# Regrouping the tokens of a fused embedding, attention and expert kernel into regular tiles

### What is the reference?

```python
x = patches_of(x)                                   # 64 x 36 x 768
h = concat([cls, x @ W_lin.T + b_lin]) + position_embeddings   # 64 x 37 x 256
h = concat([h, txt], axis=1)                        # 64 x 69 x 256
n = layernorm(h)
cq, ckv = LN(n @ W_dq), LN(n @ W_dkv)               # 64 wide each
Q = cq @ W_uq; K, V = split(ckv @ W_ukv)            # 16 heads of 16
scores = tril(Q K^T / 4); scores[scores == 0] = -inf
h = h + (softmax(scores) @ V) @ W_o.T
n = layernorm(h)
p, idx = softmax(top2(n @ gate_w.T))
h = h + sum_e p_e * (silu(n @ w1_e.T) * (n @ w2_e.T)) @ w3_e.T
```

### Which lines change?

Every image is now cut into three groups: its first 5 positions (class token and four patches), the next 32 patches and the 32 text tokens. A tile holds one group of several images: 16 tiles of 4x32 patches, 16 of 4x32 text tokens, 3 "head" tiles of 25x5, 25x5 and 14x5 rows, again 35 in all. The head tiles carry patches too, so 19 tiles are embedded where it was 18, and the class token enters as an additive row of `offset_tiled`. Each tile is written to `c_t` by one ScalarE instruction, the write of `x_t` comes ahead of it in a step, attention writes `o_t` in tile order (two instructions per image), the output stage reads `o_t` directly, the routing constants are made on GpSimd in the output stage, and the waits for the stores of that stage move from its end to the point ahead of the first gather.

```diff
+def tokens_of(t):
+    if t < BODY_TILES:
+        return t * (P // BODY), P // BODY, HEAD_ROWS, BODY
+    if t < 2 * BODY_TILES:
+        return (t - BODY_TILES) * (P // BODY), P // BODY, 1 + IMG, TXT
+    b = (t - 2 * BODY_TILES) * SPLIT
+    return b, min(SPLIT, BATCH - b), 0, HEAD_ROWS
...
+    WITH_PATCH = [HEADS_AT, *range(BODY_TILES // 2), HEADS_AT + 1, *range(BODY_TILES // 2, BODY_TILES), HEADS_AT + 2]
+    ORDER = []
+    for i, t in enumerate(WITH_PATCH):
+        if i < BODY_TILES:
+            ORDER.append(BODY_TILES + i)
+        ORDER.append(t)
...
 # first stage, GpSimd
-            pool.wait_ge(bias_in, 16)
-            for f in range(PHASES):
-                if f in (0, 2):
-                    pool.wait_ge(base_in[f // 2], 16)
-                pool.tensor_tensor(base_sb[:, f, :], base_sb[:, f, :], bias_sb[:, :], ALU.add).then_inc(base_ready, 1)
+            pool.wait_ge(base_in, 32)
+            pool.tensor_tensor(base_sb[:, :, :], base_sb[:, :, :], offset_sb[:, :, :], ALU.add).then_inc(base_ready, 1)
...
 # first stage, ScalarE
+                if active(0):
+                    act.wait_ge(xt_done, s + 1)
+                    after(act, z_done, s - 1)
+                    act.activation(x_t[s % 2][:, :, :], ps_xt[s % 2], ACT.Copy).then_inc(xt_copied, 1)
                 if active(5):
                     n = s - 5
+                    b, many, first, length = tokens_of(ORDER[n])
                     act.wait_ge(ct_done, n + 1)
                     by_batch = c_t[:, 0:TOKENS].rearrange("p (b s) -> p b s", s=S)
-                    for at, b, many, first, length in stretches(ORDER[n]):
-                        last = act.activation(...)
...
-                if active(0):
-                    act.wait_ge(xt_done, s + 1)
-                    after(act, z_done, s - 1)
-                    act.activation(x_t[s % 2][:, :, :], ps_xt[s % 2], ACT.Copy).then_inc(xt_copied, 1)
+                    act.activation(by_batch[:, b:b + many, first:first + length],
+                                   ps_ct[n % 2][:, 0:many * length].rearrange("p (b s) -> p b s", b=many),
+                                   ACT.Identity, bias=beta_sb[:, 0:1], scale=gamma_sb[:, 0:1]).then_inc(ct_copied, 1)
...
 # attention, ScalarE
-                    act.activation(o_t[:, :, b * S:(b + 1) * S], ps_o[:, :, 0:S], ACT.Copy).then_inc(o_copied, 1)
+                    at = (2 * BODY_TILES + b // SPLIT) * P + b % SPLIT * HEAD_ROWS
+                    act.activation(o_t[:, :, at:at + HEAD_ROWS], ps_o[:, :, 0:HEAD_ROWS], ACT.Copy)
+                    by_kind = o_t[:, :, 0:2 * BODY_TILES * P].rearrange("p u (g b r) -> p u g b r", g=2, r=BODY)
+                    act.activation(by_kind[:, :, :, b, :], ps_o[:, :, HEAD_ROWS:S].rearrange("p u (g r) -> p u g r", g=2),
+                                   ACT.Copy).then_inc(o_copied, 1)
...
 # output stage
-            for n in range(3):
-                sp.wait_ge(h_stored[n], 16 * len(range(n, N, 3)))
-                sp.wait_ge(xn2_stored[n], 16 * len(range(n, N, 3)))
...
+            # GpSimd, ahead of its loop: five iotas, memset of ones, five casts, four affine_selects
...
-                if active(0):
-                    after(act, wo_done, s - 1)
-                    by_batch = o_t[:, :, 0:TOKENS].rearrange("p k (b s) -> p k b s", s=S)
-                    for at, b, many, first, length in stretches(s):
-                        last = act.activation(o_tile[s % 2]..., by_batch..., ACT.Copy)
-                    last.then_inc(o_ready, 1)
...
-                pe.wait_ge(o_ready, t + 1)
+                n = real_rows(t)
...
-                    mm = pe.matmul(ps_wo[t % 4], o_tile[t % 2][:, k, :], w_o_sb[:, k, :], start=(k == 0),
-                                   stop=(k == DK - 1))
+                    mm = pe.matmul(ps_wo[t % 4][0:n, :], o_t[:, k, t * P:t * P + n], w_o_sb[:, k, :], start=(k == 0), stop=(k == DK - 1))
...
 # routing
-            dve.wait_ge(made, 7)
-            link(dve.tensor_copy(tie_rank[:, :], iota_i[:, 0:E]))
-            link(dve.tensor_copy(tile_no[:, :], iota_i[:, E:E + TILES]))
-            link(dve.tensor_copy(place[:, :], place_i[:, :]))
-            link(dve.tensor_copy(token_f[:, :], token_i[:, :]))
-            link(dve.tensor_scalar(trash_row[:, :], iota_i[:, P - 1:P], float(TOKENS + 1), None, ALU.add))
+            dve.wait_ge(made, 15)
...
+            for n in range(3):
+                pool.wait_ge(env["h_stored"][n], 16 * len(range(n, NT, 3)))
+                pool.wait_ge(env["xn2_stored"][n], 16 * len(range(n, NT, 3)))
             for n in range(AHEAD):
                 pool.wait_ge(source_known, n + 1)
                 gather(n)
```

More of the change, by code:

```diff
@@ L29 @@
 TOKENS = BATCH * S
-TOKEN_TILES = -(-TOKENS // P)
+HEAD_ROWS = 5
+BODY = 32
+SPLIT = P // HEAD_ROWS
+BODY_TILES = BATCH * BODY // P
+HEAD_TILES = -(-BATCH // SPLIT)
+TOKEN_TILES = 2 * BODY_TILES + HEAD_TILES
 PADDED = TOKEN_TILES * P
@@ L90, in build @@
         pads_cleared = sem("pads_cleared")
+        before = sb(ctx, "before", [P, P])
+        ones = sb(ctx, "ones", [P, P])
+        real = sb(ctx, "real", [P, HEAD_TILES])
+        tie_rank = sb(ctx, "tie_rank", [P, E])
+        tile_no = sb(ctx, "tile_no", [P, TILES])
+        place = sb(ctx, "place", [P, P])
+        token_f = sb(ctx, "token_f", [P, TOKEN_TILES])
+        trash_row = sb(ctx, "trash_row", [P, 1])
+        made = sem("route_consts")
+        store = sb(ctx, "store", [P, 3 * (ROW + D)])
+        h_out = [store[:, n * ROW:(n + 1) * ROW] for n in range(3)]
+        xn2 = [store[:, 3 * ROW + n * D:3 * ROW + (n + 1) * D] for n in range(3)]
+        h_stored = [sem(f"h_stored{n}") for n in range(3)]
+        xn2_stored = [sem(f"xn2_stored{n}") for n in range(3)]
         until_gate(nc, sb, ps, sem, locals())
@@ L103, in until_gate @@
         zero_rows = sb(ctx, "zero_rows", [P, D])
-        c_t = sb(ctx, "c_t", [P, PADDED])
+        c_t = sb(ctx, "c_t", [P, TOKENS + ROWS])
         rows = sb(ctx, "rows", [P, TOKEN_TILES, ROW])
@@ L150, in row_of, with real_rows @@
     return rows[:, bass.ds(t, 1), 0:D].rearrange("p a d -> p (a d)")
[L153 to L166, removed]
+def tokens_of(t):
[5 more added lines that the diff above has]
+    return b, min(SPLIT, BATCH - b), 0, HEAD_ROWS
+def real_rows(t):
+    b, many, first, length = tokens_of(t)
+    return many * length
 def load_swapped(sp, env, c):
@@ L198, in front @@
         w_lin_sb = env["W3"][:, 0:FK * D].rearrange("p (k d) -> p k d", k=FK)
[L199 to L203, removed]
+        base_sb = env["W3"][:, FK * D:(FK + 2) * D].rearrange("p (f d) -> p f d", f=2)
+        offset_sb = env["W3"][:, (FK + 2) * D:(FK + 4) * D].rearrange("p (f d) -> p f d", f=2)
+        at = (FK + 4) * D
+        wq_heads, wk_heads = (
+            env["W3"][0:DH, at + n * HEADS * PROJ:at + (n + 1) * HEADS * PROJ].rearrange("p (h c) -> p h c", h=HEADS)
+            for n in range(2))
         w_down_sb = sb(ctx, "w_down_sb", [P, DK, WIDE])
@@ L250, in steps, with with_patch @@
                 body(s, lambda k: 0 <= s - k < N)
-        def is_image(n):
-            return 0 <= n < N and ORDER[n] < IMG_TILES
+        def with_patch(n):
+            return 0 <= n < N and ORDER[n] in PATCH_NO
         def wait_rows(eng, n):
             t = ORDER[n]
[L258 to L261, removed]
-            else:
-                eng.wait_ge(cls_ready, 1)
-                eng.wait_ge(pads_made, 1)
+            if t in PATCH_NO:
+                eng.wait_ge(emb_added, PATCH_NO[t] + 1)
+            else:
+                eng.wait_ge(text_in[PART_OF[t - BODY_TILES]], 16)
         @block.sync
@@ L268, in _ @@
             sp.dma_start(w_lin_sb[:, :, :], env["w_lin"].rearrange("(k p) d -> p k d", p=P)).then_inc(w_lin_in, 16)
-            for m in range(IMG_TILES):
+            for m in range(EMBEDDED):
                 if m >= LOADS:
@@ L301, in _ @@
             pool.memset(zero_rows[:, :], 0.0).then_inc(consts_ready, 1)
[L302 to L305, removed]
+            pool.memset(c_t[:, TOKENS:TOKENS + ROWS], 0.0).then_inc(c_t_cleared, 1)
             for n in range(4):
@@ L337, in _ @@
                 part = slice(sum(PARTS[:q]), sum(PARTS[:q + 1]))
-                act.dma_start(rows[:, IMG_TILES + part.start:IMG_TILES + part.stop, 0:D],
+                act.dma_start(rows[:, BODY_TILES + part.start:BODY_TILES + part.stop, 0:D],
                               texts[:, part, :]).then_inc(text_in[q], 16)
@@ L395, in body @@
             def body(s, active):
-                if is_image(s + 1):
-                    m = ORDER[s + 1]
+                if with_patch(s + 1):
+                    t = ORDER[s + 1]
+                    m = PATCH_NO[t]
                     dve.wait_ge(emb_mm, m + 1)
-                    dve.wait_ge(base_ready, min(m, PHASES - 1) + 1)
-                    dve.tensor_tensor(rows[:, m, 0:D], ps_emb[m % 2], base_sb[:, m % PHASES, :],
+                    dve.wait_ge(base_ready, 1)
```

(80 more changed lines are left out.)

79 lines of the change are left out of this document (27 added, 52 removed).

### What did one profiled run look like?

One profiled execution on the slowest core, in us unless ns is written; L12 is line 12 of the kernel. 1 busy time (PEld: TensorE's weight loads), 2 busy tenths in 40 slices (PEclk: granted clock), 3 DMA queues, 4 the chain that ended last, 5 costly groups with the idle time before them and its releaser, 6 DMA issues. The chain is left out here.

```text
span 936.9 us, 26722 instructions
## 1 busy us (share of the span) xinstructions
PE 842.0 (90%) x9681; PEld 738.1 (79%) x9682; DVE 456.5 (49%) x1644; ACT 535.1 (57%) x1401; POOL 358.4 (38%) x496
## 2 busy tenths in 40 slices
PE   6878689999999999776186999999999999999994
PEld 5767568888888887443086999999999999999994
DVE  3344468988888889465792222222222222222221
ACT  1455558777777777577164554555455545554550
POOL 4323313332223333233172544454444544454442
PEclk9899979999999999799597999999999999999997
DMA  9430022222100000144401233223322232223332
GB/s 290 155 103 3 1 78 74 64 96 62 53 13 13 13 3 4 51 169 169 185 1 29 47 48 54 46 45 46 52 48 45 46 51 49 45 45 50 50 41 23
DMA packets 42253, 57.55 MB, mean 61 GB/s; under 512 B 5329, under 2 KB 35345, under 8 KB 42161
## 3 DMA queue, kind: packets, MB, share of 16 engines
q0 software_dynamic: 14592, 19.93, 13.5%
q1 hardware_dynamic: 23360, 29.56, 9.9%
q10 hardware_dynamic: 4208, 6.83, 2.2%
HBM read 34.81 MB, written 19.20 MB: 58 GB/s over the span
## 5 line engine op out<-in xcount | busy, mean ns | idle before, releaser
L1282 PE MATMUL ps_h<-x_t,w_tile 128*128 128x128 f32 x2432 | 286.4, 277 | 1.7 <-ACT w_tile L1230 1.7
L1282 PEld LDWEIGHTS ps_h<-x_t,w_tile 128*128 128x128 f32 x2432 | 279.9, 194 | 2.1 <-ACT w_tile L1230 2.1
L1058 POOL DMA_INDIRECT out<-y_sb,dest x76 | 120.6, 1587 | 201.0 <-DVE source L1180 155.0
L1186 DVE TENSOR_TENSOR hidden_t<-gated,ps_h 128x512 f32<-128x512 f32 x76 | 52.3, 688 | 258.5 <-PE ps_h L1282 255.0
L1230 ACT ACTIVATE w_tile<-W 128x1024 f32 x152 | 152.3, 1049 | 24.9 <-issue 24.9
L586 POOL TENSOR_TENSOR probs<-probs,inv_sum 128x72 f32<-128x72 f32 (+2 forms) x192 | 77.0, 429 | 186.2 <-DVE inv_sum L769 186.2
L1291 PE MATMUL ps_y<-W,hidden_t 128*128 x608 | 143.7, 380 | 0.0
L1225 ACT ACTIVATE x_t<-ps_xt_moe 128x256 f32<-128x256 f32 x76 | 29.1, 383 | 179.5 <-PE ps_xt_moe L1272 179.5
L1291 PEld LDWEIGHTS ps_y<-W,hidden_t 128*128 128x128 f32 x608 | 110.0, 191 | 11.6
L1029 POOL DMA_INDIRECT x_in<-normed_rows,source x76 | 80.6, 1060 | 36.2 <-issue 22.4
L698 PE MATMUL ps_pt<-ident,probs 128*24 128x128 f32 (+2 forms) x576 | 89.4, 283 | 3.1 <-POOL probs L586 2.2
(11 more groups left out here) (159 smaller groups left out, 1320.6 us busy)
## 6 DMA issues: line engine op xcount, KB each, us to landing
W<-w SPq DMA_DIRECT2D x16, 512.0 KB, 4.8
W<-patches SPq DMA_DIRECT2D x18, 384.0 KB, 10.6
out<-h_out SPq DMA_DIRECT2D x35, 128.0 KB, 1.7
normed_rows<-xn SPq DMA_DIRECT2D x35, 128.0 KB, 1.7
W<-w ACTq DMA_DIRECT2D x8, 512.0 KB, 7.6
c_swap<-c_t SPq DMA_DIRECT2D x32, 69.8 KB, 2.1
rows<-txt ACTq DMA_DIRECT2D x3, 512.0 KB, 16.8
x_in<-normed_rows,source POOLq DMA_INDIRECT x76, 2.9
```

The lines of the kernel that those rows point to most:

```text
L1058: pool.indirect_dma_start(out=out[:, :], out_offset=bass.IndirectOffsetOnAxis(ap=dest[par][:, 0:1], axis=0), in_=y_sb[par][:, :], in_offse ...
L1186: dve.tensor_tensor(hidden_t[1 - par][:, :, :].rearrange("p c t -> p (c t)"), gated[:, :], ps_h[1 - par][:, 1, :], ALU.mult).then_inc(hidd ...
L1282: mm = pe.matmul(ps_h[1 - par][:, half, c * P:(c + 1) * P], w_tile[1 - par][:, k, half * HID + c * P:half * HID + (c + 1) * P], x_t[1 - pa ...
```

### How fast was the old version?

| what | us |
|---|---|
| first stage, to the end of its last write to `c_t` | 0 to 116.2 |
| attention, first matmul to last copy to `o_t` | 116.5 to 385.1 |
| output stage: first to last start of the residual addition (35 tiles) | 388.1 to 441.0 |
| first instruction of the routing | 446.8 |
| first row gather of the expert tiles, end of the span | 495.2, 936.9 |
| busy of TensorE matmul, VectorE, ScalarE, GpSimd | 842.0, 456.5, 535.1, 358.4 |

### What was expected?

TensorE was taken to pace the first stage and attention, and the h_out buffer loop the output stage. 938.0 - 19.2 (first stage) + 1 (attention) - 0.5 (output) - 3.9 (routing) = 915.4, say 916 us, between 908 and 926.

### Faster or slower?

Run time went down by 2.7%.

The changed kernel took 912.24 us in the median of four runs (910.91 to 916.32), against 937.4 us before (935.11 to 942.03). The ratio is 0.9733, with a 95% interval from 0.9684 to 0.9782. The profiled execution took 910.91 us and its span is 909.2 us, so the two spans differ by 27.7 us. That is 2.5 us more than the medians do, since the profiled execution was the fastest of the changed kernel and lay above the median of the kernel before.

A forecast was written before the change was run, and what follows sets the result against it.

The forecast's parts named there:

- The main step: First stage: with x_t copied first and one piece per tile, TensorE's projection wait vanishes, about 17 us gained.
- The wait per pair: First stage: projection's wait for the x_t copy, about 1.0 us for each of 17 pairs, 17 us gained.
- The start of the stage: First stage's start: one addition readies the position rows, estimated gain 3 us.
- The extra embedded tile: First stage: one more embedded tile, twelve matmuls at 39.4/171 us each, 2.8 us lost.
- the drain: End of first stage, where the c_t pieces stand between transposes: estimated gain 2 us.
- The second copy to `o_t`: Attention, ScalarE: most of its 0.29 us hides in the 0.40 us before the next p_t copy; 1 us lost.
- the pace was right: Output stage: stays at 1.5 us per tile because the normalizing write frees h_out; only 0.5 us gained, at its start.
- The routing: Routing's first reduction starts 3.9 us earlier without the wait for the stores, the iotas and the five casts.

### Why was the prediction right?

It said 916 us, with a range from 908 to 926 us, and the kernel took 912.24 us. The main step held; several sizes were off, and part of the agreement is luck, as shown below. The distances below are read from profiled executions, in which the change is worth 27.7 us where the medians give 25.2 us.

**The main cause is the order of two copies on ScalarE in the first stage.** TensorE sets the pace there. Before, its projection waited in every pair of tiles for the copy of `x_t`, which stood on ScalarE behind the write of `c_t` in one to four pieces. With nothing but `x_t` put first, the kernel before took 918.19 us in place of 937.95 us, and a pair took 4.18 us in place of 5.53 us. With nothing but `x_t` put behind again, the changed kernel took 925.04 us, and a pair took 5.05 us. The prediction named this wait and this cause. The order alone leaves 3.4 us of the first stage's gain to the rest of the change (97.97 against 94.57 us). That an instruction which is ready stays behind an earlier one on ScalarE is what the Trainium skill says of it ("PSUM — Partial Sum Buffer", Engine vs sequencer instructions: ScalarE's queue is strictly first in, first out); the trace agrees, as `x_t` of one tile began at 41.78 us, behind the last piece of `c_t`, although its transposes (39.96 us, 0.38 us long) had been done for 1.4 us. Of these, 0.6 us are ScalarE's wait for the input of `c_t`, which even a single piece would have kept, and 0.8 us the three pieces. The paces say the same: a piece is worth 0.24 us (below), and 4.18 + 0.6 + 3 x 0.24 us makes 5.5 us.

**The regular tiles matter only as long as the order is the old one.** A pair took 5.53 us with three pieces ahead of `x_t`, 5.29 us with two and 5.05 us with one, so a piece is worth 0.24 us. With `x_t` first a pair takes 4.18 us with one piece and with one to four. The larger part of the change, the regrouping, thus gave nothing to the steady part of the first stage.

**The wait per pair was sized too small and the pairs were counted too many, and the two cancel.** The prediction took 15.3 us of TensorE's idle time in fifteen pairs, 1.0 us each, and counted 17 pairs, 17 us. The pace of a pair gave back 5.53 - 4.18 = 1.35 us, or 1.1 us in the few pairs with two pieces. The weight loads of the same matmuls had shown 18.9 us, 1.26 us each, which is nearer. But only thirteen pairs gained. In those, from the addition of step 7 to the last one of an embedded tile, the kernel before needs 71.4 us and with `x_t` first 54.3 us: 17.1 us. That this meets the 17 us is luck.

**The start of the stage was worth about 4.5 us and not 3 us.** The stage takes one tile per step; in step 7, when VectorE adds the position rows, the changed kernel stands at 27.35 us, the one before at 34.63 us, and the one before with `x_t` first at 34.52 us. Of these 7.3 us, one embedding is only put off: the new order begins with a text tile and ends with three patch tiles in a row, so the changed kernel has embedded four tiles by then and the kernel before five, and one takes 2.75 us at the full clock. It is ahead by 2.7 us already in step 1 (12.69 against 15.39 us), and by 2.9 us in step 3. The other 4.4 us come between steps 3 and 5. There TensorE waited 1.13 us in the kernel before, until 20.56 us, because the position rows came late: GpSimd could ready them only at 18.82 us, after a load of 896 KB, and in the changed kernel at 11.11 us. For the same matmuls TensorE then took 9.74 us (20.56 to 30.30 us) where the changed kernel took 6.47 us (16.56 to 23.03 us), 3.3 us more. TensorE's granted clock was 0.50 (the 1.2 GHz level) from 24 to 28 us, so that the twelve matmuls of an embedding took 4.07 us; in the changed kernel it stayed at 1.00, and they took 2.75 us. The prediction counted the rows that come sooner and left this term out, although the profile before shows a granted clock of 0.66 from 20 to 30 us.

Whether the short wait brought the clock down in the kernel before is not shown. A longer one does: with the position rows of the changed kernel loaded later, TensorE stood idle for 5.45 us, the clock fell to 0.50 for about seven microseconds and step 7 came 6.5 us later. The Trainium skill ("TensorE: Matmul & The Clock Gate", What's actually happening) says that a gate lets through a share of the clock's pulses according to how busy TensorE has been; the trace agrees, with 0.50 behind the gap of 5.45 us and 1.00 without it.

**The end of the stage came out 1.2 us better than forecast.** The extra embedded tile was put at 2.8 us and the drain at 2 us of gain. Besides the one that was put off, the extra embedding cost 3.2 us (60.3 us for fifteen in the changed kernel from step 7 on, against 54.3 us for thirteen in the kernel before with `x_t` first, less 2.75 us). The drain, from the last such addition to attention's first matmul, fell from 10.5 to 6.9 us, 3.6 us; 1.4 us of this came with the order alone. So the stage gained 17.1 + 4.5 - 3.2 + 3.6 = 22.0 us against the 17 + 3 - 2.8 + 2 = 19.2 us forecast.

**Attention was right in kind.** The second copy to `o_t` was to cost 1 us at most through its hiding place. The copy of `p_t` still starts 0.40 us after the first copy, and the stage took 268.2 us against 268.6 us. With `x_t` first in the kernel before, and still one copy, it took 267.3 us, so the second copy cost between nothing and 0.9 us.

**In the output stage the pace was right and the gain 1.3 us larger than forecast.** ScalarE's 16.7 us of copies to `o_tile` went, and the usual distance of two residual additions stayed at 1.52 us. The reason given, that the addition waits for the normalizing write three tiles back to free its buffer, was shown by a run: with four buffers in place of three the additions came 1.20 us apart and the kernel took 902.8 us. The stage did gain 1.8 us, and 0.5 us were forecast, all at its start. 0.6 us lie ahead of the first addition, where TensorE no longer waits for a first copy, and 0.5 us between the first four additions. The remaining 0.7 us lie further on, where six additions of the kernel before came 1.61 us after the one ahead, as VectorE waited for TensorE 0.09 us longer, and the last one 1.64 us.

**The routing began 3.9 us sooner, as forecast, and gave 0.5 us back.** With only the waits for the stores put back at the end of the output stage, the distance from the last addition to the first reduction grew by 1.6 us; the other 2.3 us are put down to the iotas and casts, which no run took alone. But the moved waits stand on GpSimd ahead of the first gather, which now comes 1.11 us after its index and not 0.46 us; the prediction did not count that. Up to the gather, moving them is worth 0.8 us.

### What carries over to other kernels?

Where a trace shows the pacing engine waiting for a copy, look first at what stands ahead of that copy on its own engine: a swap of a few lines gave 19.8 us here, and the whole change 25.2 us. Size such a wait by the distance between two starts of the same instruction in successive periods, or by the idle time of the weight loads, and not by the idle time of the matmuls alone. When two kernels are compared at the same step, count what each has already done by then: one that has put an embedding off looks 2.7 us faster than it is. Before counting a removed copy as a gain, follow the buffers around the loop. Here a write that freed a buffer ended just ahead of its next use; removing 16.7 us of copies gave 1.8 us in that stage, and one more buffer 10.1 us.

### What did the runs show of the hardware that was not expected?

- A gap at the start of a kernel can cost more than its length. With a wait of TensorE of 5.45 us that ended at 16.96 us, the granted clock was 0.50 from 16 to 22 us; the rows came 4.0 us later and step 7 came 6.5 us later. In the kernel before, 0.50 from 24 to 28 us followed a wait of only 1.13 us that ended at 20.56 us; that the wait caused it there is not shown. The embedding of one tile took 4.91 and 4.07 us in these stretches, against 2.75 us.
- Two loads of 256 KB moved behind two more of 384 KB in the queue came into use 4.0 us later. From 4 to 16 us the DMA engines moved 239 to 391 GB/s in the stretches of 2 us, 334 GB/s in the mean, and by that rate the two blocks alone are 2.4 us (an estimate). The rest is not explained.
- With six waits on semaphores whose values had long been reached ahead of it, GpSimd's first gather came 1.11 us after its index, without them 0.46 us. With eight such waits it was 1.09 us, so this is not a price per wait; what it is stays open.
- A write of 4 to 32 columns by ScalarE took 0.35 to 0.38 us, and one of 128 columns 0.46 us, so one tile in three pieces took 0.94 us.
